# Preparing the second attention's weights inside the first attention, down projections three units behind, and the last scale chain on VectorE

**Trace summary.** The page is one execution under the profiler, slowest core; times in us unless marked ns, Lnnn a source line. Parts: engine busy times, 40 slices in busy tenths (PEclk is TensorE's granted clock), DMA queues, the critical chain, the costliest instruction groups (busy, mean ns, idle before and its releaser), DMA issues. The chain is left out here.

```text
span 1788.0 us, 45017 instructions
## 1 busy us (share of the span) xinstructions
PE 1587.2 (89%) x16664; PEld 1228.1 (69%) x16664; DVE 1237.1 (69%) x3664; ACT 1002.6 (56%) x1742; POOL 777.7 (43%) x964
## 2 busy tenths in 40 slices
PE   4699999877899999999999578899887699999997
PEld 3355666546778888888888445666554388898874
DVE  4778888856446655555667478998988357757767
ACT  4377878664435444444533345676654358677752
POOL 4155657787320100010064443333465244677765
PEclk8799999999999999999999879999999799999999
DMA  5655646232164465355454243332333547799954
GB/s 161 142 119 119 137 111 139 55 109 83 50 205 152 145 200 188 117 185 195 128 157 133 65 101 81 73 70 57 67 79 88 204 141 238 234 299 289 314 176 141
DMA packets 297739, 257.03 MB, mean 144 GB/s; under 512 B 198079, under 2 KB 270187, under 8 KB 296248
## 3 DMA queue, kind: packets, MB, share of 16 engines
q1 hardware_dynamic: 271288, 168.84, 35.4%
q0 software_dynamic: 26240, 85.32, 14.6%
HBM read 102.98 MB, written 107.74 MB: 118 GB/s over the span
## 5 line engine op out<-in xcount | busy, mean ns | idle before, releaser
L1751 PE MATMUL ps<-m_xT,m_w_halves 128*128 128x256 f16 x3360 | 414.6, 273 | 0.0
L1751 PEld LDWEIGHTS ps<-m_xT,m_w_halves 128*128 128x128 f16 x3360 | 329.8, 98 | 39.5 <-ACT a_probs L1206 0.4
L1206 ACT ACTIVATE a_probs<-ps 128x1024 f32<-128x1024 f32 (+1 forms) x256 | 234.7, 917 | 164.8 <-PE ps L1033 161.5
L1782 PE MATMUL ps<-m_w_halves,m_hiddenT 128*128 128x256 f16 x1680 | 231.2, 274 | 14.8 <-DVE m_hiddenT L1911 12.1
L1836 ACT ACTIVATE m_hiddenT<-m_hidden 128x256 f16<-128x256 f32 x280 | 116.4, 416 | 210.8 <-DVE m_hidden L1906 209.2
L1330 POOL TENSOR_TENSOR a_probs<-a_probs,a_half_above 128x512 f32<-128x512 f32 x128 | 164.2, 1284 | 137.4 <-ACT a_probs L1206 136.8
L1033 PE MATMUL ps<-a_Q,a_K 32*128 32x256 f16 (+1 forms) x2048 | 147.0, 263 | 67.2 <-DVE a_neg_max L1424 30.2
L1911 DVE TENSOR_TENSOR m_hiddenT<-m_hidden,m_hiddenT 128x256 f16<-128x256 f32 x280 | 119.6, 427 | 124.8 <-ACT m_hiddenT L1836 124.6
L1702 POOL DMA_DIRECT2D expert_out<-m_y x40 | 29.1, 727 | 383.4 <-DVE m_y L1894 191.3
L1782 PEld LDWEIGHTS ps<-m_w_halves,m_hiddenT 128*128 128x128 f16 x1680 | 163.3, 98 | 40.0 <-DVE m_hiddenT L1911 17.5
L1427 DVE TENSOR_REDUCE a_qT<-ps 128x4 f16<-128x1024 f32 x128 | 156.7, 1224 | 48.1 <-PE ps L1044 47.1
(11 more groups left out here) (314 smaller groups left out, 3029.4 us busy)
## 6 DMA issues: line engine op xcount, KB each, us to landing
routed<-m_zeros POOLq DMA_DIRECT2D x32, 768.0 KB
r_space<-routed SPq DMA_DIRECT2D x48, 512.0 KB
routed_out<-m_y SPq DMA_DIRECT2D x48, 512.0 KB
r_w_load<-in_L_w SPq DMA_DIRECT2D x24, 896.0 KB, 7.2
dispatched<-r_x_halves SPq DMA_DIRECT2D x10, 1024.0 KB, 5.3
expert_out<-m_y POOLq DMA_DIRECT2D x40, 256.0 KB, 2.6
a_ctx_in<-in_ctx SPq DMA_DIRECT2D x32, 256.0 KB, 3.0
m_experts_load<-in_L_experts SPq DMA_DIRECT2D x18, 384.0 KB, 3.5
```

Source lines behind the costliest of these rows:

```text
L1206: A(pr[:, g % 2, 2 * jp:2 * jp + 2, :], SC[:, :, 0:SPAN], ACT.Exp, scale=1.0 / math.sqrt(DH)).then_inc(asem["ex"], 1)
L1751: last = mm(psum[:, v % HB, m * CH:(m + 1) * CH], wh[u][:, ws_, m, d_ * F0 + f_ * P:d_ * F0 + (f_ + 1) * P], xT[:, q % XB, xs_ * KT + d_, ...
L1782: last = mm(down_of(q, t), hT[:, hs_, f_, t * P:(t + 1) * P], wh[u][:, ws_, 2, f_ * D:(f_ + 1) * D], start=f_ == 0 and k == 0, stop=f_ == ...
```

**Old kernel.**

| | before |
| --- | --- |
| median of 3 runs | 1790.59 us (1787.74 to 1793.9) |
| the profiled execution | 1790.15 us, span 1788.0 us |
| TensorE busy over the span | 1587.2 us (89%) |
| 0 to 30 us: TensorE, VectorE, ScalarE, GpSimd busy | 8.24, 14.08, 13.06, 13.55 of 30 us |
| 430 to 460 us: the same | 19.81, 7.49, 9.47, 18.32 of 30 us |
| 650 to 700 us: the same | 50.00, 30.86, 24.77, 5.12 of 50 us |
| 900 to 950 us: the same | 46.47, 36.11, 17.03, 30.27 of 50 us |
| 950 to 1000 us: the same | 43.35, 36.56, 15.71, 22.35 of 50 us |

**Reference program.**

```python
    x = x + tanh(g_xattn[0]) * attention0(layernorm(x), ctx)      # 16 heads of 16, soft bias instead of a mask
    x = x + tanh(g_ffn[0]) * experts0(layernorm(x))
    x = x + tanh(g_xattn[1]) * attention1(layernorm(x), ctx)      # rotary tables, causal band of 128
    x = x + tanh(g_ffn[1]) * experts1(layernorm(x))
...
    # experts0: 8 experts, 2 of them for a token, at most 80 rows of an expert from one sequence
    h1 = jnp.einsum('ebcm,emh->ebch', dispatch, w1)
    h3 = jnp.einsum('ebcm,emh->ebch', dispatch, w3)
    expert_out = jnp.einsum('ebch,ehm->ebcm', jax.nn.silu(h1) * h3, w2)
```

**Change tried.** Only the first attention's weights stay in the setup block. The second set is prepared inside the first attention: weight halves, bias transposes, the output bias and the rotary tables are put between the steps of passes -3 and -2, on TensorE, ScalarE and VectorE. In the experts the down projections from unit 35 on run three units behind the hidden values rather than two. The scale of the last two sequences (14 and 15) is computed by VectorE in 12 steps at the end of pass 17 rather than begun there and continued by GpSimd behind its scatters. With it the routing of these two sequences moves: normalisation before the work of unit 16 rather than behind it, transposes from unit 19 to 17, logits from 21 to 19, positions from 26 to 23.

```diff
+    def last_pair_step(dve, k):
+        before = PAIR_STEPS * (B // 2 - 1)
+        dve.wait_ge(scaled, before + k)
+        if k == 0:
+            dve.wait_ge(asem["agg"], 2 * B)
+        scale_ops(nc.vector, slice((B - 2) * TT, B * TT), k)\
+            .then_inc(scaled, 1 if k < SCALE_STEPS - 1 else PAIR_STEPS - SCALE_STEPS + 1)
...
     def pair_newton(pool, L, p, k):
...
-        breps = [later["o"][:, :, :].rearrange("p g s -> p (g s)").rearrange("p (i g n) -> p i g n", i=2, g=G),
-                 later["ctx"][:, :, :, :].rearrange("p a t d -> p (a t d)").rearrange("p (i g n) -> p i g n", i=2, g=G)]
+        breps = later["o"][:, :, :].rearrange("p g s -> p (g s)").rearrange("p (i g n) -> p i g n", i=2, g=G)
...
-        bhis = [later["K1"][:, L, 0:3, :] for L in range(2)]
+        bhis = [later["K1"][:, 3 * L, 0:3, :] for L in range(2)]
...
-        rope_in = later["xn"][:, :, :, :].rearrange("p a t d -> p (a t d)")[:, 0:2 * S].rearrange("p (i s) -> p i s", i=2)
+        rope_in = r_xn[:, :, 1, :]
...
         def by_head(t):
...
+        def bias_transposes(pe, L):
+            pe.wait_ge(b_rep, L + 1)
+            for i in range(2):
+                for g in range(G):
+                    last = nc.tensor.transpose(psum[:, 4 * L + 2 + i, g * P:(g + 1) * P], breps[:, i, g, :], ident32[:, :])
+            last.then_inc(b_T, 1)
+        def output_bias(pe, L):
+            pe.wait_ge(bv_rep, L + 1)
+            pe.wait_ge(w_sc, L + 1)
+            for c in range(KT):
+                last = nc.tensor.matmul(psum[:, 0, 0:D], bvrs[L][:, c, :], raw[L][:, 3, c, 0:D], start=c == 0,
+                                        stop=c == KT - 1)
+            last.then_inc(bo_mm, 1)
+        def spread_bias(act, L):
+            nc.scalar.activation(breps[:, :, :, :], bcols[L][:, :, :].unsqueeze(3).broadcast_to([P, 2, G, P]), ACT.Copy)\
+              .then_inc(b_rep, 1)
+        def weight_upper(act, L, i):
+            A = nc.scalar.activation
+            if i == 3:
+                act.wait_ge(w_sc, L + 1)
+            dst = split(L, i)[:, 0]
+            if i < 2:
+                for c in range(KT):
+                    last = A(dst[:, c], heads16(L, i)[:, c], ACT.Copy)
+                last.then_inc(w_hi, 1)
+            else:
+                A(dst, raw[L][:, i, :, 0:D], ACT.Copy).then_inc(w_hi, 1)
+        def bias_upper(act, L):
+            A = nc.scalar.activation
+            act.wait_ge(b_T, L + 1)
+            for i, t in enumerate(layer_weights[L][4:6]):
+                A(by_head(bhis[L][:, i, :]), bias_rows(L, i), ACT.Copy)
+                A(by_head(t[0:1, :]), bias_rows(L, i)[0:1], ACT.Copy)
+        def output_bias_upper(act, L):
+            A = nc.scalar.activation
+            act.wait_ge(bo_sum, L + 1)
+            A(layer_weights[L][6][0:1, :], brows[L][0:1, :], ACT.Copy)
+            A(bhis[L][SLOT:SLOT + 1, 2, :], brows[L][SLOT:SLOT + 1, :], ACT.Copy).then_inc(b_hi, 1)
+        def scale_output(dve, L):
+            nc.vector.tensor_scalar(raw[L][:, 3, :, 0:D], raw[L][:, 3, :, 0:D], gate[:, 2 * L:2 * L + 1], None, ALU.mult)\
+              .then_inc(w_sc, 1)
+        def weight_lower(dve, L, i):
+            V = nc.vector
+            dve.wait_ge(w_hi, 4 * L + i + 1)
+            if i < 2:
+                for c in range(KT):
+                    V.tensor_tensor(split(L, i)[:, 1, c], heads16(L, i)[:, c], split(L, i)[:, 0, c], ALU.subtract)
+            else:
+                V.tensor_tensor(split(L, i)[:, 1], raw[L][:, i, :, 0:D], split(L, i)[:, 0], ALU.subtract)
+        def output_bias_sum(dve, L):
+            dve.wait_ge(bo_mm, L + 1)
+            for p0 in (0, SLOT):
+                row = brows[L][p0:p0 + 1, :]
+                last = nc.vector.scalar_tensor_tensor(row, row, gate[p0:p0 + 1, 2 * L:2 * L + 1], psum[p0:p0 + 1, 0, 0:D],
+                                                      ALU.mult, ALU.add)
+            last.then_inc(bo_sum, 1)
+        def bias_lower(dve, L):
+            V = nc.vector
+            dve.wait_ge(b_hi, L + 1)
+            for i, t in enumerate(layer_weights[L][4:6]):
+                V.tensor_tensor(by_head(t[SLOT:SLOT + 1, :]), bias_rows(L, i)[SLOT:SLOT + 1],
+                                by_head(bhis[L][SLOT:SLOT + 1, i, :]), ALU.subtract)
+            V.tensor_tensor(layer_weights[L][6][SLOT:SLOT + 1, :], brows[L][SLOT:SLOT + 1, :], bhis[L][SLOT:SLOT + 1, 2, :],
+                            ALU.subtract).then_inc(b_set, 1)
...
             @block.tensor
             def _(pe):
...
+                pe.wait_ge(consts_loaded, 32)
+                bias_transposes(pe, 0)
+                output_bias(pe, 0)
...
             @block.scalar
             def _(act):
...
+                act.wait_ge(weights_in[0], WEIGHTS_IN[0])
+                spread_bias(act, 0)
+                for i in range(4):
+                    weight_upper(act, 0, i)
+                act.wait_ge(b_set, 1)
+                bias_upper(act, 0)
+                output_bias_upper(act, 0)
...
             @block.vector
             def _(dve):
-                V = nc.vector
...
-        pro.close()
+                dve.wait_ge(weights_in[0], WEIGHTS_IN[0])
+                scale_output(dve, 0)
+                for i in range(4):
+                    weight_lower(dve, 0, i)
+                for m in range(2):
+                    row_stats(dve, 0, m)
+                    mean_and_var(dve, 0, m)
+                output_bias_sum(dve, 0)
+                for k in range(SCALE_STEPS):
+                    scale_step(dve, 0, 0, k)
+                bias_lower(dve, 0)
+        def second_tensor(pe, i, s):
+            if (i, s) == (-3, 1):
+                bias_transposes(pe, 1)
+            if (i, s) == (-3, 5):
+                output_bias(pe, 1)
+            if (i, s) == (-3, 7):
+                for k in range(2):
+                    for t in range(TT):
+                        last = nc.tensor.transpose(psum[:, 1, (k * TT + t) * P:(k * TT + t + 1) * P],
+                                                   rope_in[:, k, t * P:(t + 1) * P], ident32[:, :])
+                last.then_inc(r_T, 1)
+            if (i, s) == (0, 0):
+                pe.wait_ge(b_set, 3)
+                pe.wait_ge(b_rep, 4)
+        def second_scalar(act, i, s):
+            if (i, s) == (-3, 0):
+                spread_bias(act, 1)
+            if (i, s) in ((-3, 0), (-3, 1), (-3, 3), (-3, 5)):
+                weight_upper(act, 1, (s + 1) // 2)
+            if (i, s) == (-2, 1):
+                bias_upper(act, 1)
+            if (i, s) == (-2, 3):
+                act.wait_ge(r_T, 1)
+                for k, t in enumerate((cos, sin)):
+                    nc.scalar.activation(t[:, :, :], psum[:, 1, k * 2 * P:(k + 1) * 2 * P]
+                                         .rearrange("p (t n) -> p t n", t=TT)[:, :, 0:DH], ACT.Copy).then_inc(b_rep, 1)
+            if (i, s) == (-2, 5):
+                output_bias_upper(act, 1)
+        def second_vector(dve, i, s):
+            if (i, s) == (-3, 0):
+                scale_output(dve, 1)
+            if (i, s) in ((-3, 1), (-3, 2), (-3, 4), (-3, 6)):
+                weight_lower(dve, 1, s // 2)
+            if (i, s) == (-2, 0):
+                output_bias_sum(dve, 1)
+            if (i, s) == (-2, 6):
+                bias_lower(dve, 1)
+        return pro, second_tensor, second_scalar, second_vector
...
-            setup(v, kT2, qT2, half, dict(probs=pr, o=o, ctx=xin, xn=xn, on=on, K1=K1))
+            pro, second_tensor, second_scalar, second_vector = setup(v, kT2, qT2, half, dict(probs=pr, o=o, on=on, K1=K1))
+            pro.close()
...
+                        if not causal_band:
+                            second_tensor(pe, i, s)
...
-                    for unit in range(2 * 8, first.LAST + 2):
+                    for unit in range(2 * 8, first.LAST + 3):
...
             @block.scalar
...
+                        if not causal_band:
+                            second_scalar(act, i, s)
...
                 def newton(i, s):
-                    if not L and (i, s) == (B + 2, 0):
-                        for k in range(2, 16):
-                            pair_newton(pool, L, B // 2 - 1, k)
...
+                        if not causal_band:
+                            second_vector(dve, i, s)
...
-                        if not L and (i, s) == (B + 1, 6):
-                            p = B // 2 - 1
+                        if not L and i == B + 1 and s in (6, 7):
+                            for k in range(6 * (s - 6), 6 * (s - 5)):
+                                last_pair_step(dve, k)
...
-                if unit == 19:
+                if unit == 17:
...
-                if unit == 21:
+                if unit == 19:
...
-                if unit == 26:
+                if unit == 23:
...
                 if unit < LAST:
...
-                if unit - 2 >= V0:
-                    down(unit - 2, 0)
-                    down(unit - 2, 1)
```

(31 more changed lines are left out.)

**Effect.** Faster: a run takes 0.77% less time than it did.

| | before | after |
| --- | --- | --- |
| median | 1787.74 us (5 runs, 1784.59 to 1793.9) | 1773.02 us (5 runs, 1770.65 to 1776.34) |
| ratio to before, 95% interval | | 0.9923 (0.9902 to 0.9943), that is 13.8 us (10.2 to 17.5) |
| the profiled execution, and its span | 1790.15, 1788.0 us | 1773.02, 1771.2 us |

The kernel is faster by 0.77%.

The account below looks back on a forecast made before the run. The prediction took the change to act in three stages, each bound differently: start -2, between attention and experts -0.5, units of the experts -11. Sum -13.5 us, from 1790.6 to 1777 us, range 1768 to 1787.

Parts of the forecast that it names:

- the start: Setup and first attention pass: attention starts 6.5 us earlier, near 22.9 us, the first pass gives 4.5 back; net -2 us.
- the stall: Between attention and experts: TensorE's stall ends 4 us earlier, at 445.9, but two units of 1.96 us follow; net -0.5 us.
- the distance: Experts from 880 us on: a third unit of distance removes 11 of 17.6 us of down projections' waits for the lower half.

**Why the prediction was right in its sum and wrong in its terms.**

The main cause: the second attention's weights, biases and tables were prepared in the setup block, ahead of everything, and are now prepared in the idle time of the first attention's first passes; that gave about half of the gain. With this part alone in the kernel before (and the row statistics put ahead of the bias sum, 1.5 us of it by the traces) the kernel took 1779.37 us, a ratio of 0.9963 (6.6 us, 4.1 to 9.1); with this part alone taken back out of the changed kernel it took 1779.63 us, 0.9962 against 0.9923, 0.0039 or 7.0 us. The whole change gave 13.8 us (0.9923). The rest is in the first experts: the lead (the time by which an event of the changed kernel comes earlier than the same event before, in the profiled executions) grew there by 5.1 us, from 9.58 at their first unit to 14.69 us at the second attention's start. (Of the 9.58 us some 1.9 are chance: the kernel before, profiled once more, came to that unit 1.9 us earlier itself.) The growth is shared by the moved routing and the third unit of distance: 1.6 us fall away without the first, 1.7 us without the second, and with neither nothing is left (-0.3 us); the rest either of them can bring, since both act on the same wait, of 3.88 us, that is told below.

The prediction had 2 us for the start, 0.5 for the stall and 11 for the distance, 13.5 together, and 14.7 us between the medians came (13.8 by the ratio). The start brought 5 to 7 us and not 2, the two changes around the experts some 5 and not 11.5. That the sum came out is luck: the two errors, of about 5 and 6 us, had opposite signs.

**The setup: right mechanism, mis-sized term.** It said that the attention would start near 22.9 us rather than at 29.44, and that the first pass, a chain of latencies, would give back 4.5 of these 6.5 us. The start came at 22.11 us. But the pass gave back little: with the setup block whole again the first scores came at 44.67 us and after the change at 40.01, 4.7 us of the 5.9 us between their first normalisations were still there, and at the experts' first unit 5.3 us. TensorE's mean granted clock over the first 100 us was 0.88 in both executions, so it is no rival here. Another 1.5 us of the earlier start come from the row statistics, put ahead of the bias sum, which the prediction didn't price by themselves. The work was priced at its durations, as if each piece stood in the chain. It stands in the gaps: in the stretch from the first normalisation to the first scores VectorE was busy 7.29 of 16.50 us before and 11.48 of 17.90 after, ScalarE 8.02 and 12.75, and the stretch grew by 1.4 us only.

```profile
29.40:45.90 16.50, 12.51 (x84) 9.25 (x84) 7.29 (x21) 8.02 (x14) 6.08 (x32) 0.81 0.36 88
```

```profile
22.10:40.00 17.90, 14.89 (x100) 12.20 (x100) 11.48 (x30) 12.75 (x29) 7.91 (x32) 0.81 0.41 96
```

(Columns: stretch, length, busy us of TensorE's matmuls, its weight loads, VectorE, ScalarE, GpSimd, granted clock, DMA share, GB/s; the first line is before, the second after.)

**The stall between attention and experts: right, and not the whole of that part.** It said that with the scale chain on VectorE the stall can end only 4 us earlier, since ScalarE's normalisation of sequence 15 still waits for GpSimd's lower half of sequence 13, and that two units of 1.96 us now come behind it; 0.5 us. The last transposes of the stall started at 436.40 instead of 449.87 us, 3.7 us more than the 9.73 us that the units ahead of it were early, and at unit 21 the lead had grown by 0.53 us. What was not seen is what the moved routing does next. TensorE's work on the positions came three units earlier, the logits in front of it only two, so four units rather than five stood between them to cover VectorE's choice of experts. TensorE waited 3.51 us for the choice instead of 2.20, and its clock fell: the next 12 matmuls took 2.33 instead of 1.47 us, the six behind them 1.49 instead of 0.82. That lost 3.0 us from unit 21 to 29, 1.3 by the wait and 1.7 by the clock. Then it won 6.15 us back by unit 44. In the kernel before, ScalarE waited 7.88 us at unit 39 for a load of the second layer's expert weights, and TensorE 3.88 us in turn. That load stands in SyncE's queue behind a load of rows which waits for the last scatters (SyncE stood 45.5 us for them before, 39.3 after); with the routing earlier, it was issued 1.79 us instead of 6.84 us behind unit 38's start, and TensorE didn't wait. In the timelines, before:

```profile
507.66 0.58 SPq L1676 DMA_DIRECT2D m_experts_load<-in_L_experts  x1
...
511.50 0.84 ACT L1865 ACTIVATE m_experts_halves<-m_experts_load 128x768 f16<-128x768 f32 x1 [7.88 <-DMA m_experts_load<-in_L_experts]
...
514.03 1.46 PE L1782 MATMUL ps<-m_w_halves,m_hiddenT 128*128 128x256 f16 x6 [3.88 <-DVE m_hiddenT L1911]
```

and after:

```profile
494.87 0.58 SPq L1748 DMA_DIRECT2D m_experts_load<-in_L_experts  x1
...
499.60 0.84 ACT L1939 ACTIVATE m_experts_halves<-m_experts_load 128x768 f16<-128x768 f32 x1 [3.71 <-DMA m_experts_load<-in_L_experts]
```

With the old routing in the changed kernel neither the loss nor the early load was there: the load was issued 7.84 us behind unit 38's start, and TensorE waited 2.76 us. With the third unit taken out as well the load was issued at 6.59 us and the wait was 3.43: 1.25 us later would make it 4.68, and the 1.96 us of a unit off that give 2.72, so the third unit took up one unit's time of this wait.

**The third unit of distance: the step that failed.** It said that of 17.6 us of waits for VectorE's lower half behind 880 us, 11 would go, since each is shorter than a unit and VectorE, busy 36.11 of 50 us, could catch up. With the distance alone undone the changed kernel took 1775.31 us, 0.9916 (0.9888 to 0.9945), which is no difference that the runs can tell; by the traces it is 1.7 us. Two readings failed.

First, 17.6 us was the sum of TensorE's matmuls (6.9 us in 11 waits) and its weight loads (10.6 us in 14), which wait for the same event side by side. Of the 6.9 us, 2.4 were the two waits in the drain (what is left of down projections and combining behind the last unit), which the prediction itself left out, so 4.5 us were there to be won.

Second, VectorE's busy share was taken for room. Where TensorE waited it had none. It works in order: product, lower half, combining. Between product and lower half it stands 0.48 us in nearly every unit for ScalarE's upper half (14.5 us in 30 waits from 917 to 982 us). In VectorE's timeline after the change a unit with combining and scale steps takes from 924.57 to 927.08 us, 2.51 us, where TensorE needs 1.96:

```profile
924.57 0.42 DVE L1977 TENSOR_TENSOR m_hidden<-ps,m_silu 128x256 f32<-128x256 f32 x1
925.48 0.42 DVE L1982 TENSOR_TENSOR m_hiddenT<-m_hidden,m_hiddenT 128x256 f16<-128x256 f32 x1 [0.48 <-ACT m_hiddenT L1908]
925.82 0.87 DVE L879 SCALAR_TENSOR_TENSOR x_res<-r_w_load,gather_weight,x_res 128x256 f32<-128x256 f32 x2
926.61 0.15 DVE L192 TENSOR_TENSOR newton<-newton,mean_var 128x4 f32<-128x4 f32 x1
...
927.08 0.42 DVE L1977 TENSOR_TENSOR m_hidden<-ps,m_silu 128x256 f32<-128x256 f32 x1
```

From unit 248 to 258 VectorE took 2.48 us a unit on average, before and after the change. A lack that lasts for so many units uses up a longer distance once. The first two waits of this burst (1.30 and 0.52 us at units 252 and 253) went away, but five others came as before, one unit later (in units 255 to 261, 1.95 us together), and two more in units 273 and 275. So the lead grew by 2.05 us from unit 240 to the last one (14.92 to 16.97), and the drain behind the last unit took 2.3 us of it back (16.97 to 14.69). With the lower half put behind the combining, so that the combining fills the 0.48 us, TensorE's waits fell from 5.7 to 0.5 us, and the kernel took 1766.92 us, 0.9891 (0.9873 to 0.991). By the traces that is 7.6 us at the second attention's start, and 4.2 of them came in the drain, where VectorE had less left to do: its last lower half ended 3.9 us behind the last unit's start, 7.4 us after the change. In VectorE's timeline the wait between product and lower half is gone, and the same unit takes from 923.33 to 925.25 us, 1.92 us:

```profile
923.33 0.41 DVE L1977 TENSOR_TENSOR m_hidden<-ps,m_silu 128x256 f32<-128x256 f32 x1
923.67 0.87 DVE L879 SCALAR_TENSOR_TENSOR x_res<-r_w_load,gather_weight,x_res 128x256 f32<-128x256 f32 x2
...
924.92 0.42 DVE L1982 TENSOR_TENSOR m_hiddenT<-m_hidden,m_hiddenT 128x256 f16<-128x256 f32 x1
925.25 0.42 DVE L1977 TENSOR_TENSOR m_hidden<-ps,m_silu 128x256 f32<-128x256 f32 x1
```

The Trainium skill, "Perfetto Trace Analysis", section "Identifying the Most-Contended Engine", takes the occupancy of VectorE as a fair measure of how close one is to the roofline, the engine's limit. Read as room, the occupancy misled here: VectorE was busy 35.21 of 46.00 us (77%) from 917 to 963 us, and 12.35 of 16.00 us (77%) in the part from 922 to 938 us, where it set the pace and TensorE waited for it five times. The other 23% became room only when the combining was put into the gaps. The next section there, "Optimization Strategy", has the question that was left out: which semaphore an engine waits for in its gaps, and what updates it.

What stays open: the second layer. From the second attention's start to the end of the span the lead changed by -3.1 us with two units of distance (12.25 to 9.1), by 2.1 after the change (14.69 to 16.8) and by 3.0 with the setup part alone (12.83 to 15.8), though no edit changes the second layer's own work. Parts of 1 to 2 us could therefore not be told from the kernels' times; they rest on one trace of each kernel. Between the experts' first unit and the second attention such a reading is steady: there the two executions of the kernel before keep their distance to 0.2 us (1.90 to 2.06).

**What to carry to other kernels.**

Ask for the waits of one engine alone before a number of a line goes into a sum: a matmul and its weight load wait for the same event and are listed together. A longer distance between producer and consumer buys one burst; against a lack that lasts, look at what the slower engine waits for inside its own unit, and put other work into that gap: moving one line was worth 5.7 us here by the ratios (7.6 by the traces), the longer distance 1.7 by the traces. And work moved into a first pass that is all latency can cost far less than its durations, if it is cut into pieces and the engines were idle for half of that pass: here the first pass grew by 1.4 us for 4.2 us more of VectorE's work and 4.7 of ScalarE's.

**What the runs showed of the hardware.**

A pause of TensorE cost more here than its own length. Before, TensorE stood 10.19 us, and the next unit ran at the low one of its two levels (granted clock 0.50 from 450 to 455 us, 1.2 GHz): unit 19 to unit 20, 18 matmuls of 256 columns, took 3.84 us (451.74 to 455.58), in the steady part 1.965 us at 1.00 (2.4 GHz). The Trainium skill, "TensorE: Matmul & The Clock Gate", section "Wait — 56ns, not 53.3ns?", gives the distance of matmul starts as N ÷ 1.2 GHz when cold and N ÷ 2.4 GHz + 2.5 ns when warm; for 256 columns an estimate from that is 213.3 and 109.2 ns, or 3.84 and 1.965 us for 18, and this trace agrees with both. After the change the clock fell behind a wait of 3.51 us too: the 12 matmuls behind it took 2.33 us instead of 1.47 (granted clock 0.61 from 458.60 to 460.70 us).

The clock in the first 100 us differs between two executions of one and the same kernel: a mean of 0.78 in the first profile of before, with low stretches up to 73 us (0.50 from 67 to 73) and behind 80 and 90 us (0.66 each), and of 0.85 in the second, which has none behind 73 us. The first unit of the experts came 1.9 us earlier in the second, which is as much as two of the parts that this study set out to tell apart.
